# Low halves of q and k computed once and copied by GpSimd, and half of GELU's inner terms made by GpSimd, in a transformer block on one core

## The edit

The slots of q become high, low, high, low, and those of k high, low, low, high. One VectorE instruction per sequence (`lo`) writes slot 1 of both q and k, and two copies of 128 x 256 float16 (`dup`) fill the second low slots: on VectorE for sequence 0, on GpSimd for sequences 1 to 7. The six odd groups of `u_in` move from VectorE to GpSimd, where each is an addition in place (`u_sq` plus a constant) and a multiplication by u, the second waiting for the first. The lists of all five engines are in a new order; work and sizes of TensorE and ScalarE stay the same.

```diff
--- before.py
+++ after.py
@@ -51,6 +51,8 @@
 NPART = 4
 WARM_UNITS = 14
 PB = 4
+DUP_DVE = 1
+U_IN_POOL = (1,3,5,7,9,11)
 FILLS = 11
 LN_EPS = 1e-6
 NORM_EPS = 1e-12
@@ -86,70 +88,70 @@
...
     "PE": """
...
     "ACT": """
...
     "DVE": """
...
+        stats1:0 silu:0 norm1:0 stats1:1 ada:0 bias:0 stats1:2 vb:0 norm1:1 stats1:3 stats1:4 read_qk:0 norm1:2
+        sums:0 norm1:3 read_qk:1 qk_norm:0 sums:1 norm1:4 norm1:5 norm1:6 lo:0 dup:0 read_qk:2 norm1:7 sums:2
+        read_qk:3 ada:1 max:0 max:1 sums:3 p_lo:0 p_lo:1 read_qk:4 lo:1 max:2 max:3 lo:2 sums:4 p_lo:2 p_lo:3
...
+        stats2:1 max:16 o:6 p_lo:15 u_in:0 p_lo:16 hid:0 max:17 norm2:1 x1:2 o:7 max:18 p_lo:17 o_div:3 lo:7
+        max:19 p_lo:18 hid:1 max:20 stats2:2 u_in:2 p_lo:19 o:8 norm2:2 p_lo:20 hid:2 x1:3 max:21 out:0 max:22
...
     "POOL": """
...
+        rstd1:0 rstd1:1 rstd1:2 rstd1:3 rstd1:4 v_parts:0 v_parts:1 v_parts:2 qk_norm:1 xg1:0 xg1:1 unit:1
+        unit:2 xg1:2 v_parts:3 dup:1 xg1:3 xg1:4 dup:2 xg1:5 xg1:6 qk_norm:2 unit:3 unit:4 v_parts:4 xg1:7 dup:3
+        dup:4 qk_norm:3 xg2:0 unit:5 unit:6 rstd2:0 xg2:1 v_parts:5 dup:5 qk_norm:4 v_parts:6 u_sq:0 rstd2:1
+        dup:6 unit:7 u_sq:1 u_in:1 v_parts:7 dup:7 xg2:2 u_sq:2 rstd2:2 u_sq:3 xg2:3 u_in:3 rstd2:3 u_sq:4
+        u_sq:5 u_in:5 xg2:4 rstd2:4 u_sq:6 u_sq:7 u_in:7 u_sq:8 xg2:5 rstd2:5 u_sq:9 u_in:9 u_sq:10 xg2:6
...
     "SP": """
...
+        flip_p:5 flip_k:3 flip_p:6 flip_p:7 flip_k:4 flip_q:3 flip_p:8 flip_q:4 flip_p:9 flip_p:10 flip_p:11
...
@@ -282,7 +284,9 @@
         qkn = sem("qkn")
         qkn0 = sem("qkn0")
         q_hi, k_hi = sem("q_hi"), sem("k_hi")
-        q_lo, k_lo = sem("q_lo"), sem("k_lo")
+        qk_lo = sem("qk_lo")
+        q_dup0, k_dup0 = sem("q_dup0"), sem("k_dup0")
+        q_dup, k_dup = sem("q_dup"), sem("k_dup")
         qT_in = [sem("qT_in0"), sem("qT_in1")]
         kT_in = [sem("kT_in0"), sem("kT_in1")]
         s_ps = sem("s_ps")
@@ -311,6 +315,8 @@
         u_done = sem("u_done")
         sq2_done = sem("sq2_done")
         in_done = sem("in_done")
+        in_done_pool = sem("in_done_pool")
+        cube_done = sem("cube_done")
         tanh_done = sem("tanh_done")
         hid_done = sem("hid_done")
         gelu_done = sem("gelu_done")
@@ -322,6 +328,11 @@
         def cols(b):
 
             return slice(b * S, (b + 1) * S)
+
+        def inner(n):
+
+            k = sum(j <= n for j in U_IN_POOL)
+            return (in_done_pool, k) if n in U_IN_POOL else (in_done, n + 1 - k)
 
         block = ctx.enter_context(nc.Block())
 
@@ -347,8 +358,12 @@
             for step, i in steps("SP"):
                 if step in ("flip_q", "flip_k"):
 
-                    a, split, dst, landed = ((0, q_lo, qT, qT_in) if step == "flip_q" else (1, k_lo, kT, kT_in))
-                    sp.wait_ge(split, i + 1)
+                    a, first, split, dst, landed = ((0, q_dup0, q_dup, qT, qT_in) if step == "flip_q" else
+                                                    (1, k_dup0, k_dup, kT, kT_in))
+                    if i < DUP_DVE:
+                        sp.wait_ge(first, i + 1)
+                    else:
+                        sp.wait_ge(split, i + 1 - DUP_DVE)
                     if i >= 4:
                         sp.wait_ge(s_ps, UB * (i - 3))
                     sp.dma_start_transpose(out=dst[:, i % 4], in_=stack[:, i % 2, a].rearrange("p h t d -> p (h t d)")
@@ -427,6 +442,11 @@
                     nc.gpsimd.tensor_tensor(
                         qk[:, i % 4].rearrange("p a h d -> p (a h) d"), qk[:, i % 4].rearrange("p a h d -> p (a h) d"),
                         qk_y[:, i].unsqueeze(2).broadcast_to([P, 2 * H, D]), ALU.mult).then_inc(qkn, 1)
+                elif step == "dup":
+
+                    pool.wait_ge(qk_lo, i + 1)
+                    nc.gpsimd.tensor_copy(stack[:, i % 2, 0, :, 3], stack[:, i % 2, 0, :, 1]).then_inc(q_dup, 1)
+                    nc.gpsimd.tensor_copy(stack[:, i % 2, 1, :, 2], stack[:, i % 2, 1, :, 1]).then_inc(k_dup, 1)
                 elif step == "xg1":
 
                     if i == 0:
@@ -443,12 +463,23 @@
                     pool.wait_ge(stats2, i + 1)
                     b = slice(i, i + 1)
                     rsqrt(rstd[:, 1, b], ln_a[:, 1, b], 1).then_inc(rstd2, 1)
+                elif step == "u_in":
+
+                    n = i
+                    pool.wait_ge(sq2_done, n + 1)
+                    nc.gpsimd.tensor_scalar(u_sq[:, n % 2], u_sq[:, n % 2], 1.0 / GELU_CUBE, None, ALU.add
+                                            ).then_inc(cube_done, 1)
+                    pool.wait_ge(cube_done, U_IN_POOL.index(n) + 1)
+                    if n >= 2:
+                        pool.wait_ge(tanh_done, n - 1)
+                    nc.gpsimd.tensor_tensor(u_in[:, n % 2], u_sq[:, n % 2], u[:, n % 4], ALU.mult
+                                            ).then_inc(in_done_pool, 1)
                 elif step == "u_sq":
 
                     n = i
                     pool.wait_ge(u_done, GT * n + GT)
                     if n >= 2:
-                        pool.wait_ge(in_done, n - 1)
+                        pool.wait_ge(*inner(n - 2))
                     nc.gpsimd.tensor_tensor(u_sq[:, n % 2], u[:, n % 4], u[:, n % 4], ALU.mult).then_inc(sq2_done, 1)
 
         @block.scalar
@@ -490,8 +521,8 @@
                         act.wait_ge(qkn0, 1)
                     else:
                         act.wait_ge(qkn, i)
-                    a, dst, done, landed = ((0, slice(0, 2), q_hi, qT_in) if step == "hi_q" else
-                                            (1, slice(0, 4, 2), k_hi, kT_in))
+                    a, dst, done, landed = ((0, slice(0, 4, 2), q_hi, qT_in) if step == "hi_q" else
+                                            (1, slice(0, 4, 3), k_hi, kT_in))
                     if i >= 2:
                         act.wait_ge(landed[i % 2], 16 * (i // 2))
                     nc.scalar.copy(stack[:, i % 2, a, :, dst],
@@ -550,7 +581,7 @@
                 elif step == "tanh":
 
                     n = i
-                    act.wait_ge(in_done, n + 1)
+                    act.wait_ge(*inner(n))
                     if n >= 2:
                         act.wait_ge(hid_done, n - 1)
                     nc.scalar.activation(u_th[:, n % 2], u_in[:, n % 2], ACT.Tanh,
@@ -631,8 +662,7 @@
                 elif step == "read_qk":
                     dve.wait_ge(qk_ps, i + 1)
                     if i >= 4:
-                        dve.wait_ge(q_lo, i - 3)
-                        dve.wait_ge(k_lo, i - 3)
+                        dve.wait_ge(qk_lo, i - 3)
                     if i == 0:
                         dve.wait_ge(bias_set, 1)
                     nc.vector.tensor_tensor(qk[:, i % 4].rearrange("p a h d -> p (a h d)"), ps_qk[:, :], bias_qk[:],
@@ -660,14 +690,17 @@
                     nc.vector.tensor_tensor(
                         qk[:, 0].rearrange("p a h d -> p (a h) d"), qk[:, 0].rearrange("p a h d -> p (a h) d"),
                         qk_y[:, 0].unsqueeze(2).broadcast_to([P, 2 * H, D]), ALU.mult).then_inc(qkn0, 1)
-                elif step in ("lo_q", "lo_k"):
-
-                    a, hi, lo, split, done = ((0, slice(0, 2), slice(2, 4), q_hi, q_lo) if step == "lo_q" else
-                                              (1, slice(0, 4, 2), slice(1, 4, 2), k_hi, k_lo))
-                    dve.wait_ge(split, i + 1)
-                    nc.vector.tensor_tensor(stack[:, i % 2, a, :, lo],
-                                            qk[:, i % 4, a].unsqueeze(2).broadcast_to([P, H, 2, D]),
-                                            stack[:, i % 2, a, :, hi], ALU.subtract).then_inc(done, 1)
+                elif step == "lo":
+
+                    dve.wait_ge(q_hi, i + 1)
+                    dve.wait_ge(k_hi, i + 1)
+                    nc.vector.tensor_tensor(stack[:, i % 2, :, :, 1], qk[:, i % 4], stack[:, i % 2, :, :, 0],
+                                            ALU.subtract).then_inc(qk_lo, 1)
+                elif step == "dup":
+
+                    dve.wait_ge(qk_lo, i + 1)
+                    nc.vector.tensor_copy(stack[:, i % 2, 0, :, 3], stack[:, i % 2, 0, :, 1]).then_inc(q_dup0, 1)
+                    nc.vector.tensor_copy(stack[:, i % 2, 1, :, 2], stack[:, i % 2, 1, :, 1]).then_inc(k_dup0, 1)
                 elif step == "max":
 
                     dve.wait_ge(s_ps, i + 1)
```

More of the change, by code:

```diff
@@ L88 @@
     "PE": """
[L89 to L108, removed]
@@ L109 @@
-    "ACT": """
[L110 to L124, removed]
@@ L125 @@
-    "DVE": """
[L126 to L139, removed]
@@ L140 @@
-    "POOL": """
[L141 to L145, removed]
@@ L146 @@
-    "SP": """
[L147 to L152, removed]
+        fill:0 ada:0 flip_x:0 fill:1 fill:2 vb:0 qk:0 fill:3 flip_x:1 fill:4 fill:5 fill:6 v:0 qk:1 v:1 fill:7
@@ new lines @@
+        fill:8 fill:9 flip_x:2 ada:1 ada:2 flip_x:3 qk:2 v:2 ada:3 qk:3 ada:4 v:3 scores:0 scores:1 flip_x:4
```

(59 more changed lines are left out.)

## What the kernel has to compute

```python
def attn(xin):
    qkv = (xin @ Wqkv.T + qkv_bias).reshape(Bs, Lx, 3, H, D)
    ...
    qn = q / jnp.maximum(jnp.linalg.norm(q, axis=-1, keepdims=True), 1e-12) * sm
    kn = k / jnp.maximum(jnp.linalg.norm(k, axis=-1, keepdims=True), 1e-12)
    p = jax.nn.softmax(jnp.einsum('bhqd,bhkd->bhqk', qn, kn) + attn_bias, axis=-1)
    o = jnp.einsum('bhqk,bhkd->bhqd', p, v)
    ...
    return o @ Wproj.T + bproj

def _gelu_tanh(u):
    return 0.5 * u * (1.0 + jnp.tanh(c * (u + 0.044715 * u ** 3)))

x = x + attn(_ln(x) * (scale1 + 1.0) + shift1) * gamma1
h = _gelu_tanh((_ln(x) * (scale2 + 1.0) + shift2) @ Wfc1.T + bfc1)
x = x + (h @ Wfc2.T + bfc2) * gamma2
```

## Where the time went without the edit

| | before |
|---|---|
| median of 3 runs | 167.94 us (167.82 to 171.44) |
| profiled execution, its own time | 167.89 us |
| its span in the trace | 166.1 us |
| TensorE busy | 147.3 us (89%) |
| VectorE busy | 135.4 us (82%) |
| ScalarE busy | 114.6 us (69%) |
| GpSimd busy | 73.8 us (44%) |
| chain that ended last | TensorE 45%, VectorE 35%, DMA 6%, GpSimd 5% |

### Its profile

The page is one execution under the profiler, slowest core; times in us unless marked ns, Lnnn a source line. Parts: engine busy times, 40 slices in busy tenths (PEclk is TensorE's granted clock), DMA queues, the critical chain, the costliest instruction groups (busy, mean ns, idle before and its releaser), DMA issues.

```text
span 166.1 us, 3925 instructions
## 1 busy us (share of the span) xinstructions
PE 147.3 (89%) x1223; PEld 114.9 (69%) x1223; DVE 135.4 (82%) x510; ACT 114.6 (69%) x328; POOL 73.8 (44%) x124
## 2 busy tenths in 40 slices
PE   7959999997757877778799999989999999999991
PEld 2626694444333544457578999988999899999991
DVE  2268499989999999999999999999999999722101
ACT  3111554798398768998899978986988896544630
POOL 3123535899889028926948444224114505301000
PEclk9996999999996999999999999999999999999999
DMA  4999916029939895694994673395384926100011
GB/s 130 314 378 430 418 79 126 0 56 190 195 67 137 171 191 101 105 177 77 183 138 96 124 115 81 66 130 116 44 132 95 97 64 123 39 13 18 6 32 32
DMA packets 54900, 21.12 MB, mean 127 GB/s; under 512 B 51040, under 2 KB 53472, under 8 KB 54368
## 3 DMA queue, kind: packets, MB, share of 16 engines
q1 hardware_dynamic: 54880, 20.88, 59.6%
HBM read 7.24 MB, written 1.05 MB: 50 GB/s over the span
## 4 chain that ended last, share of the span: by engine, by line
PE 45%; DVE 35%; DMA 6%; POOL 5%; issue 3%; ACT 2%; SPq 1%; DVEq 0%; ACTq 0%
PE ps_f L907 14%; DVE ps_u L676 8%; DVE stack L668 6%; PE ps_f1b L892 6%; PE ps_f1a L892 5%; DVE p L682 5%; PE ps_qk L814 5%; DMA xn<-x_tok_dram 4%; DVE nmax L676 3%; DMA pT<-p 3%; PE ps_f1b L760 2%; PE ps_misc L763 2%; PE ps_u L834 2%; PE ps_f1a L866 2%; PE ps_misc L823 2%
## 5 line engine op out<-in xcount | busy, mean ns | idle before, releaser
L504 ACT ACTIVATE ps_u<-ps_u,nmax 128x128 f32<-128x128 f32 x128 | 36.2, 363 | 5.6 <-DVE nmax L676 5.5
L907 PE MATMUL ps_f<-hidT,wfc 128*128 128x128 f32 x256 | 35.1, 279 | 0.3
L676 DVE CUSTOM_DVE_ANT_0 ps_u<-ps_u,sm 128x128 f32<-128x128 f32 x128 | 33.1, 320 | 0.4 <-PE ps_u L834 0.2
L907 PEld LDWEIGHTS ps_f<-hidT,wfc 128*128 128x128 f32 x256 | 31.2, 192 | 1.0 <-DVE hidT L731 0.6
L452 POOL TENSOR_TENSOR u_sq<-u 128x512 f32<-128x512 f32 x12 | 13.1, 1095 | 23.3 <-ACT u L540 23.3
L682 DVE TENSOR_TENSOR p<-ps_u,p 128x512 f16<-128x512 f32 x32 | 21.6, 681 | 0.2 <-ACT p L511 0.2
L892 PE MATMUL ps_f1a<-h2T,wfc 128*128 128x128 f32 x128 | 20.4, 282 | 0.8 <-ACT h2T L530 0.5
L892 PE MATMUL ps_f1b<-h2T,wfc 128*128 128x128 f32 x128 | 20.3, 281 | 0.2 <-ACT u L540 0.2
L511 ACT CAST p<-ps_u 128x512 f16<-128x512 f32 x32 | 19.9, 622 | 0.3
L760 PE MATMUL ps_f1b<-filler 128*128 128x512 bf16 x66 | 18.9, 400 | 0.0
L395 POOL TENSOR_TENSOR rstd<-ln_a,power 128x1 f32<-128x1 f32 (+1 forms) x13 | 9.2, 707 | 19.8 <-DVE ln_a L710 10.1
(11 more groups left out here) (111 smaller groups left out, 297.0 us busy)
## 6 DMA issues: line engine op xcount, KB each, us to landing
wfc<-w_fc_dram SPq DMA_DIRECT2D x2, 1024.0 KB, 14.0
wada<-w_ada_dram SPq DMA_DIRECT2D x1, 1024.0 KB, 9.2
xT<-x_T_dram SPq DMA_DIRECT2D x1, 1024.0 KB, 11.1
out_dram<-outT SPq DMA_DIRECT2D x8, 128.0 KB, 2.4
wqkv<-w_qkv_dram SPq DMA_DIRECT2D x1, 768.0 KB, 6.3
xn<-x_tok_dram SPq DMA_DIRECT2D x3, 256.0 KB, 7.3
wada<-w_ada_dram SPq DMA_DIRECT2D x1, 512.0 KB, 4.0
pT<-p SPq DMA_TRANSPOSE x32, 3.3
```

The costliest lines, as they stand in the source:

```text
L504: last = nc.scalar.activation(sc, sc, ACT.Exp, scale=-1.0, bias=nmax[:, i % 2, h:h + 1])
L676: last = nc.vector.tensor_tensor_reduce(out=sc, in0=sc, in1=mask, scale=-1.0, scalar=F32_MAX, op0=ALU.add, op1=ALU.min, accum_out=nmax[:, ...
L907: last = nc.tensor.matmul(ps_f2[:, c * S:(c + 1) * S], wfc2[:, m, c * P:(c + 1) * P], hidT[:, b % 2, m], start=(m == 0 and c == 0), stop=( ...
```

## Forecast, written ahead of the run

VectorE was taken to limit up to about 108 us, TensorE from 109.65 us. Of 8.6 us saved on VectorE, a little over half was taken back, leaving about 4: 167.9 - 4 = 163.9 us, range 160.5 to 168.0 us.

## Timing with the edit

New time over old: 1.0097, so slower.

| | before | after |
|---|---|---|
| median, 17 runs each | 168.61 us (166.85 to 171.44) | 170.10 us (168.27 to 171.57) |
| ratio to before | | 1.0097, 95% interval 1.0061 to 1.0134 |
| span of the profiled execution | 166.1 us | 168.4 us |

The changed kernel is 1.0% slower, and the time lies outside the range of the prediction. The executions of one kernel differ among themselves by 2 to 4%; the ratios leave out each kernel's slow executions, so they differ a little from the ratios of the medians.

A forecast was written before the change was run, and what follows sets the result against it.

The forecast's parts named there:

- the low halves: VectorE: eight of 16 instructions of 863 ns go, about 6.9 us less; two copies for sequence 0 put back 0.5 us.
- the inner terms: VectorE: six of twelve, 727 ns each, leave, 4.4 us less; three of them, 2.2 us, lie ahead of 108 us.
- a part of VectorE's saving comes through to the end: Of 8.6 us less on VectorE where it is the limit, about 4 us was to shorten the kernel.
- VectorE's instructions run longer beside a busier GpSimd: VectorE instructions may stretch; shares the take-back of a little over half of 8.6 us, without its own size.
- GpSimd would take on 15 to 18 us: GpSimd: fourteen copies and twelve inner-term passes, 15 to 18 us; already busy 13.68 of 15 us from 35 to 50 us.
- the work of TensorE can't all move forward: VectorE savings count only as far as TensorE can work earlier; included in the take-back from 8.6 us.
- The way to the other side: Early copies queue on GpSimd, scores of sequences 1 to 4 some 2 us late: 171.5 us; over 2% slower given 0.13.

## Looking back

### Why the prediction was wrong

The prediction took 8.6 us off VectorE ahead of 108 us, gave back a little over half of that, and forecast 4 us less, 163.9 us. Measured were 170.1 us for 168.6, a ratio of 1.0097 (1.0061 to 1.0134).

**The main cause: the new order of the steps, which the sum left out.** The prediction had a term for the low halves and one for the inner terms, and none for the change of every engine's list. With the old work and the new lists the kernel took 175.8 us, 1.040 (1.029 to 1.051) times the time before, about 6.7 us more. With the low halves changed as well it took 1.012 (1.0008 to 1.023) times, and the whole change 1.0097 times. With the old work the new order thus costs 4.0%, and the changed work, on top of it, gives back about 3%; the first is more. The old work was fitted into the new lists by hand, which may make the 4.0% too high and the 3% with it; their difference is measured directly. Given to one half of the kernel only, the new order cost 1.3% (0.5 to 2.1) up to the scores of unit 4, at about 50 us, and 3.7% (2.9 to 4.5) behind them; the executions of that second kernel spread over 3%, and by its two fastest the part would be about 2%.

**How the order costs.** The engines work off fixed lists, and each instruction moved changes what stands idle. In the new order with the old work VectorE was idle for 5.8 us from 20 to 110 us, where it had been idle for 2.4, and TensorE waited 8.6 us instead of 2.5 for low halves of p ahead of the scores. That the order was new is no fault by itself: with the old lists, the low halves alone made the kernel 1.044 times as long and the inner terms alone 1.037 times. The cost thus belongs to a pair of lists and work, and not to the lists alone. Only the pair of new lists and new work comes near the time before, and it stays 1% above it. The whole new work in the old lists was not run. Which moves within the new lists make this loss was not found.

**That a part of VectorE's saving comes through to the end: borne out for the low halves in the new lists, undecided for the inner terms.** The low halves were put down at 6.9 us less, with 0.5 us back for two copies. The group went from 13.4 us busy to 6.2 us, and the two copies take 0.44 us. In the new order this part took the ratio from 1.040 to 1.012 and the median from 175.8 to 171.4 us, 4.5 us, though each of the two ratios is uncertain by 1.1%. In the old lists the same part made the kernel slower. The inner terms were put down as three of them ahead of 108 us, 2.2 us. That was misread: in the trace of the kernel before, the third of the six starts at 111.1 us, so it is two, 1.5 us. With all six put back on VectorE in the changed kernel it took 1.012 (1.0008 to 1.023) for 1.0097: nothing that can be measured, though a gain of the 1 us that was hoped for would not be seen either. GpSimd needs 1576 and 1282 ns for what VectorE does in 727, and with only this part in the old lists VectorE waited 5.0 us for the tanh behind it.

**That VectorE's instructions run longer beside a busier GpSimd: longer they are, but the new order does it.** Instructions that the change doesn't touch took 4.5 us more in sum. With the old work in the new lists, where GpSimd was busy for 70.9 us and not for 93.6, they took 4.4 us more already. With only the inner terms moved, in the old lists, GpSimd was busy for 90.5 us and they took 2.3 us more. What counts most is thus which instructions of the two engines the lists bring together, and how much GpSimd has to do counts less. Start, length and engine from the timeline of the changed kernel, during the normalisation of sequence 0:

```profile
20.88 0.19 DVE L685 SCALAR_TENSOR_TENSOR qk_y<-qk_t,qk_y 128x32 f32<-128x32 f32 x1
...
21.05 0.67 POOL L426 TENSOR_TENSOR v_mid<-v_sb,v 128x256 f32<-128x256 f32 x1 [0.92 <-ACT v L517]
...
21.11 0.66 DVE L686 TENSOR_TENSOR qk_t<-qk_y 128x32 f32<-128x32 f32 x1
```

and the same instruction before:

```profile
20.79 0.19 DVE L656 TENSOR_TENSOR qk_t<-qk_y 128x32 f32<-128x32 f32 x1
```

The product of 32 elements per partition takes 0.66 us, as long as the GpSimd instruction beside it, where it took 0.19 with GpSimd idle; its neighbour at 20.88 us, with GpSimd idle, takes 0.19 too. It takes 659 ns with the old work in the new lists as well, because the new order puts GpSimd's splits of v beside this chain. The Trainium skill, page Advanced Engine Details and Errata, section VectorE Performance Modes, states that VectorE's second port to the on-chip memory is shared with GpSimd, and that GpSimd instructions and VectorE instructions in the two-port modes interfere with or block each other. The stretched groups of tensor_scalar (509 for 407 ns, 326 for 223) agree, as the section's table gives that instruction two-port modes. The product above is a tensor_tensor, to which the table gives none, and it was stretched all the same; there the measurement decides.

**That GpSimd would take on 15 to 18 us: too low.** The copies took 6.0 us and the twelve passes of the inner terms 17.2 us, 23.2 us in sum. GpSimd's busy time grew by 19.8 us, as its other instructions took 2.8 us less. The copies were short, 398 and 464 ns each; the passes were not. Waits of VectorE for GpSimd itself did not grow: 0.7 us in either kernel.

**That the work of TensorE can't all move forward.** It did not move forward at all. The chain of waits stays on TensorE from 123.4 us on, where it did so from 109.7 us before, and at 110 us TensorE had 54.1 us of work left, where it had 52.5. With about 8 us of VectorE's work removed ahead of 108 us and up to 4.5 us added as longer instructions, the same progress by 110 us needs some 4 us less busy time; from 20 to 110 us VectorE was busy for 82.7 us after 87.6, 4.9 us less. It stood about where it had stood before, or somewhat behind, and the saved time was idle time.

**The way to the other side that was named** was that the copies queue behind other GpSimd work and the scores of sequences 1 to 4 come late; it gave about 171.5 us. The time came near that, but the mechanism is not shown. In the changed kernel one group of scores, the first of sequence 1, waits 1.94 us for the transpose of k; GpSimd was idle ahead of the copy, waiting for the low halves. In another version, with eight filler matmuls more, this wait was absent and the time was the same. The first low halves of p come 3.2 us later (37.5 us for 34.3), at sequence 0, whose copies VectorE makes. The old beginning put back into the changed kernel gave 1.017 (1.010 to 1.024) and no gain. In its profile the step started at 35.7 us, but single executions with the new beginning start it at 35.6 to 37.5 us, so how much the old beginning moved the start, and what a late start costs, stays open. The clock of TensorE was tested as well: it was granted 0.85 from 35 to 50 us where it had been 0.98. Eight more filler matmuls, whose results nothing uses, brought it to 1.00 there and to 0.96 for 0.94 from 20 to 110 us, and left the time at 1.009 (1.004 to 1.014).
